# A causal mask on the diagonal squares: from a matmul on the scores to a GpSimd select on the exponentials, with a reordered attention loop

### Which function is being tuned?

```python
s = jnp.einsum('bhqd,bhkd->bhqk', q, k) / math.sqrt(DH)
alibi = slopes[:, None, None] * (i - j)
mask = jnp.triu(jnp.full((T, T), -jnp.inf, dtype=jnp.float32), 1)
s = s + alibi[None] + mask
p = jax.nn.softmax(s, axis=-1)
o = jnp.einsum('bhqk,bhkd->bhqd', p, v).transpose(0, 2, 1, 3).reshape(B, T, E)
return o @ Wp.T
```

### What does the change do?

The mask matmul goes, and with it the constant `mask_col`. In each of the 16 diagonal steps GpSimd waits for the four exponentials, then writes zeros above the diagonal of the first 128 columns of all four heads in one `affine_select` (128 partitions x 4 x 128, f32, in place), and the value matmuls of that step wait for it. In TensorE's loop the ring items of a step are laid before the score and value matmuls and no longer after them.

```diff
+DIAGONAL = [i for i, (g, kb) in enumerate(STEPS) if kb >= TPG * g]
+NDIAG = len(DIAGONAL)
...
+            def mask_probs(n, step):
+
+                g, kb = STEPS[step]
+                off = P * (kb - TPG * g)
+                pool.wait_ge(exped, (n * NSTEP + step + 1) * HPU)
+                carry_wait(n)
+                square = probs[step % 2][:, :, off:off + P]
+                nc.gpsimd.affine_select(out=square, in_=square, compare_op=ALU.is_ge, fill=0.0, base=0,
+                                        pattern=[[0, HPU], [1, P]], channel_multiplier=-1).then_inc(masked, 1)
+
             def unit(n, plan):
-                for kind, ahead, what in flat(plan):
-                    if kind == "max" and what in GROUP_END:
-                        split_neg(n + ahead, GROUP_END.index(what))
+                for step, at in enumerate(plan):
+                    if step in DIAGONAL:
+                        mask_probs(n, step)
+                    for kind, ahead, what in at:
+                        if kind == "max" and what in GROUP_END:
+                            split_neg(n + ahead, GROUP_END.index(what))
...
-                                        q_t[i][0:ROWS_EXP, h, g * GROUP + off:(g + 1) * GROUP], start=True, stop=kb < TPG * g)
-                if kb >= TPG * g:
-                    last = nc.tensor.matmul(score_ps[h][:, off:off + P], ident_b[:], mask_col[:], start=False, stop=True)
+                                        q_t[i][0:ROWS_EXP, h, g * GROUP + off:(g + 1) * GROUP], start=True, stop=True)
...
-                pe.wait_ge(exped, (n * NSTEP + step + 1) * HPU)
+                if kb >= TPG * g:
+
+                    pe.wait_ge(masked, n * NDIAG + DIAGONAL.index(step) + 1)
+                else:
+                    pe.wait_ge(exped, (n * NSTEP + step + 1) * HPU)
...
-                    after = [len(at) * (h + 1) // (HPU + 1) for h in range(HPU)] + [len(at)]
+                    first, rest = min(1, len(at)), max(0, len(at) - 2)
+                    before = [first + rest * h // (HPU - 1) for h in range(HPU)] + [len(at)]
                     done = 0
                     for h in range(HPU + 1):
-                        if h == HPU:
-                            weigh_values(n, i, step)
-                        elif step + 1 < NSTEP:
-                            scores(n, i, step + 1, h)
-                        elif not last:
-                            scores(n + 1, 1 - i, 0, h)
-                        for kind, ahead, what in at[done:after[h]]:
+                        for kind, ahead, what in at[done:before[h]]:
...
-                        done = after[h]
+                        done = before[h]
+                        if h == HPU:
+                            weigh_values(n, i, step)
+                        elif step + 1 < NSTEP:
+                            scores(n, i, step + 1, h)
+                        elif not last:
+                            scores(n + 1, 1 - i, 0, h)
```

More of the change, by code:

```diff
@@ L183, in block_kernel @@
         mask_row = sb("mask_row", [P, GROUP])
-        mask_col = sb("mask_col", [P, P], BF16)
         stats = sb("stats", [P, TILES, 6])
@@ L280, in block_kernel @@
         neg_step, neg_loaded = sem("neg_step"), [sem(f"neg_loaded{g}") for g in range(GROUPS)]
-        scored, exped, valued = sem("scored"), sem("exped"), sem("valued")
+        scored, exped, masked, valued = sem("scored"), sem("exped"), sem("masked"), sem("valued")
         o_copied, o_recip = sem("o_copied"), sem("o_recip")
@@ L436, in _ @@
             nc.gpsimd.memset(mask_row[:], 0.0).then_inc(const_step, 1)
-            nc.gpsimd.memset(mask_col[:], 0.0).then_inc(const_step, 1)
-            pool.wait_ge(const_step, 4)
+            pool.wait_ge(const_step, 3)
             for t in (ident, ident_b):
@@ L445, in _ @@
                                     pattern=[[-1, P]], channel_multiplier=1).then_inc(consts, 1)
-            nc.gpsimd.affine_select(out=mask_col[:], in_=mask_col[:], compare_op=ALU.is_ge, fill=MASKED, base=0,
-                                    pattern=[[1, P]], channel_multiplier=-1).then_inc(consts, 1)
             def x_chain(s, i, step):
@@ L569, in next_bank @@
                 return bank[:, n % 8, :]
-            pe.wait_ge(consts, 4)
+            pe.wait_ge(consts, 3)
             pe.wait_ge(lora_in, 16 * 10)
@@ L1258, in unit @@
                 empty_ring(n, k, i, flat(plan), ring_start(n), ring_slot(n, 0))
-            dve.wait_ge(consts, 4)
+            dve.wait_ge(consts, 3)
             empty_ring(0, 0, 0, LEAD_PLAN[:A_END], 0, 0)
```

### What does the profiler show before the change?

The page is one execution under the profiler, slowest core; times in us unless marked ns, Lnnn a source line. Parts: engine busy times, 40 slices in busy tenths (PEclk is TensorE's granted clock), DMA queues, the critical chain, the costliest instruction groups (busy, mean ns, idle before and its releaser), DMA issues.

```text
span 1394.3 us, 28407 instructions
## 1 busy us (share of the span) xinstructions
PE 1317.6 (95%) x8036; PEld 656.5 (47%) x8036; DVE 1150.4 (83%) x2737; ACT 785.8 (56%) x1684; POOL 227.2 (16%) x314
## 2 busy tenths in 40 slices
PE   6799999799997999999999999999999999999998
PEld 4577777577773333333333333343333333334337
DVE  8989999699998899678978969887878987898603
ACT  1333354254431466666666766676667667666782
POOL 5534344244440000000000000000000000000002
PEclk9999999899997799999999999999999999999999
DMA  6011113711127000160070070043025007000003
GB/s 214 12 36 34 34 34 65 99 34 34 34 45 94 1 2 2 20 76 2 2 95 2 2 92 6 2 59 37 3 33 65 2 2 95 2 2 2 2 1 120
DMA packets 71595, 52.22 MB, mean 37 GB/s; under 512 B 53823, under 2 KB 64855, under 8 KB 71471
## 3 DMA queue, kind: packets, MB, share of 16 engines
q1 hardware_dynamic: 71470, 50.69, 21.6%
HBM read 33.51 MB, written 16.78 MB: 36 GB/s over the span
## 4 chain that ended last, share of the span: by engine, by line
PE 66%; issue 11%; DVE 9%; DMA 6%; POOL 4%; ACT 2%; SPq 0%; DVEq 0%; POOLq 0%; ACTq 0%
PE bank L785 18%; PE bank L737 17%; PE bank L766 15%; PE bank L646 5%; DMA arena<-neg_rows 4%; PE bank L675 3%; DVE chunk_max L1210 3%; PE bank L851 2%; PE bank L639 2%; DMA qk_scratch<-arena 2%; DVE bank L1216 2%; POOL arena L456 2%; PE bank L769 2%; POOL arena L481 1%; PE bank L632 1%
## 5 line engine op out<-in xcount | busy, mean ns | idle before, releaser
L968 ACT ACTIVATE arena<-bank 128x512 f32<-128x512 f32 (+3 forms) x1280 | 592.6, 543 | 302.4 <-PE bank L766 151.1
L1210 DVE TENSOR_REDUCE chunk_max<-bank 128x1 f32<-128x512 f32 x768 | 503.8, 686 | 62.1 <-PE bank L737 56.2
L737 PE MATMUL bank<-arena 99*128 99x512 bf16 (+3 forms) x1280 | 451.5, 361 | 12.3 <-DVE chunk_max L1216 7.8
L766 PE MATMUL bank<-arena 102*128 102x512 bf16 (+3 forms) x1280 | 412.0, 353 | 15.0 <-DMA arena<-neg_rows 9.4
L785 PE MATMUL bank<-arena 128*32 128x512 f32 (+3 forms) x2560 | 303.4, 546 | 1.3 <-ACT o_t L978 1.2
L737 PEld LDWEIGHTS bank<-arena 99*128 99x128 bf16 x1280 | 121.8, 98 | 357.5 <-DVE chunk_max L1210 179.4
L1216 DVE CUSTOM_DVE_ANT_0 bank<-bank,mask_row 128x128 f32<-128x128 f32 (+3 forms) x512 | 249.4, 498 | 28.7 <-PE bank L737 25.1
L766 PEld LDWEIGHTS bank<-arena 102*128 102x128 bf16 x1280 | 125.4, 99 | 106.7 <-ACT arena L968 37.6
L519 POOL CAST neg_parts<-neg_max 128x16 bf16<-128x16 f32 x32 | 8.1, 254 | 828.5 <-DVE neg_max L1226 828.5
L769 PE MATMUL bank<-mask_col,ident_b 128*128 128x128 bf16 x512 | 105.9, 222 | 0.2
L675 PE MATMUL bank<-wd_t,arena 128*128 128x256 f32 x384 | 92.1, 389 | 11.0 <-ACT arena L927 11.0
(11 more groups left out here) (120 smaller groups left out, 1276.8 us busy)
## 6 DMA issues: line engine op xcount, KB each, us to landing
arena<-qk_scratch SPq DMA_DIRECT2D x96, 256.0 KB
qk_scratch<-arena SPq DMA_DIRECT2D x96, 128.0 KB, 1.9
out_dram<-x_all SPq DMA_DIRECT2D x8, 512.0 KB, 2.9
x_all<-in_L_attn_x_dram SPq DMA_DIRECT2D x1, 2304.0 KB, 13.9
x_all<-in_L_attn_x_dram SPq DMA_DIRECT2D x1, 1536.0 KB, 10.3
arena<-neg_rows SPq DMA_DIRECT2D x96, 4.0 KB
arena<-alibi_dram SPq DMA_DIRECT2D x8, 96.0 KB
arena<-in_L_ffn_w_down_dram SPq DMA_DIRECT2D x1, 704.0 KB, 11.5
```

Source lines behind the costliest of these rows:

```text
L737: nc.tensor.matmul(ring_ps[slot][:, 0:keys], q_t[i][0:ROWS_MAX, h, t * P:(t + 1) * P], k_t[i][0:ROWS_MAX, h, c * GROUP:c * GROUP + keys], ...
L766: last = nc.tensor.matmul(score_ps[h][:, off:GROUP], k_t[i][0:ROWS_EXP, h, kb * P:(kb + 1) * P], q_t[i][0:ROWS_EXP, h, g * GROUP + off:(g ...
L968: nc.scalar.activation(probs[step % 2][:, h, off:GROUP], score_ps[h][:, off:GROUP], ACT.Exp).then_inc(exped, 1)
L1210: V.tensor_reduce(dst, ring_ps[slot][:, 0:keys], AX.X, ALU.max).then_inc(ring_taken, 1)
```

### How long did it take before?

| | us |
|---|---|
| median of 3 runs | 1403.73 |
| span of the profiled execution | 1394.3 |
| TensorE busy | 1317.6 (95%) |
| VectorE busy | 1150.4 (83%) |
| ScalarE busy | 785.8 (56%) |
| GpSimd busy | 227.2 (16%) |
| mask matmuls (line 769), 512 of them, busy | 105.9 |
| score matmuls (line 766), 1280 of them, busy | 412.0 |
| value matmuls (line 785), 2560 records, busy | 303.4 |
| maxima matmuls (line 737), 1280 of them, busy | 451.5 |

### What was predicted before the run?

The prediction took TensorE to set the pace in diagonal steps, with VectorE close behind. From 1403.7 us it took 20 for the masks and added 6 for the select, 1389.7, and said 1389 us, range 1373 to 1406.

### Did it help?

New time over old: 1.0135, so slower.

The changed kernel took 1419.47 us (median of 4 runs, 1417.05 to 1424.33) against 1402.35 us for the kernel before in the same rounds: 1.0135 times as long, 95% interval 1.011 to 1.016. It became 1.35% slower, 17.1 us by the two medians and some 19 us by that ratio.

The account below looks back on a forecast made before the run.

Parts of the forecast that it names:

- The worth of the mask matmuls: TensorE, diagonal steps: 512 mask matmuls removed at 0.06 us each, 31 us, of which two thirds arrive, 20 us gained.
- The cost of the select: GpSimd, behind the exponentials: at most 1.17 us fits 1.66 us slack; 4 us lost in first groups, 2 us more allowed.
- The split in GpSimd's queue: Splits of maxima share GpSimd's queue with the select; covered, with the last unit's few ring items, by 2 us.
- the last 2 us: Allowance for the last unit's few ring items to cover the select and for splits of maxima sharing GpSimd's queue.
- the strongest way to the other side: GpSimd blocks on a split awaiting VectorE; selects 0.4 us late on most of 128 diagonal steps, costing 51 us: 1424 us.
- The order of TensorE's items: TensorE's loop: the reordering mostly turns the same cycle of items by one place and is worth nothing by itself.

### Why was the prediction wrong?

The main cause of the measured outcome: GpSimd works off its instructions in order, and in each of the six inner units (1 to 6 of 0 to 7) the select of one of the 40 steps, step 23, stood behind a split of negated maxima that waits for VectorE. It came 3.14 us after its exponentials, TensorE stood for 2.03 us, and behind five of the six stands its clock fell to half (behind four of six in a repeat of the same kernel). With this select queued ahead of that split and nothing else altered, the kernel went from 1.0135 to 1.0006 of the time before, 18 us. The Trainium skill ("PSUM — Partial Sum Buffer", "Engine vs sequencer instructions") says that the queues of ScalarE, VectorE and GpSimd are strict FIFO; the trace agrees, with GpSimd idle for 1.68 us while a select whose data was complete waited in its queue.

The account, each term from one pair of kernels, as shares of the time before (1% is 14 us):

| step | from, to | us |
|---|---|---|
| mask matmuls away, nothing in their place | 1 to 0.9901 | -14 |
| the select, well placed in GpSimd's order | 0.9901 to 0.9930 | +4 |
| TensorE's new order | 0.9930 to 1.0006 | +11 |
| the select of step 23 behind the split | 1.0006 to 1.0135 | +18 |

The 95% interval of a single term is some 3 to 5 us to either side; that of the select alone is not clear of zero.

- The worth of the mask matmuls. The prediction put each at 0.06 us of TensorE, all 512 at 31 us, and let two thirds arrive, 20 us. The 0.06 us are right: with no mask at all narrow steps such as step 37 shortened by 0.24 us, four distances. The share was too high. Without the masks the kernel gained 12.7 us, 41% of 31 (14 us by the ratio). The prediction read its share from one stretch, the diagonal of a unit's last query group, and there the time did arrive: steps 35 to 38 shortened by 0.83 of 0.96 us. In the third group TensorE already waited for VectorE to empty a ring bank; in step 21 that wait grew from 0.37 to 0.60 us, and the step kept its 2.45 us. And in step 10 the wait for the DMA that brings the negated maxima grew, from 9.4 to 13.2 us over the six inner units.
- The cost of the select. The prediction let it take at most 1.17 us in 1.66 us of slack, with 4 us lost in the first groups of the units and 2 us in the last unit and on splits. It took 0.634 us. Well placed, and with TensorE's items in their old order, it cost about 4 us by the times; TensorE waited for it for 0.46 us in the first step of most units and for some 1.9 us in the last unit. As a duration, and in these two places, this step was right.
- The split in GpSimd's queue. The prediction allowed for it within the last 2 us. This is the step that failed: it cost 18 us. The prediction did name such waiting as the strongest way to the other side, at 1424 us, but as 0.4 us on most of 128 steps; in truth it was one step a unit, in six units, with 3.14 us of lateness. That 1424 us lies near the measured 1419 is luck. The kernel held what was needed: its plan puts the split of the next unit's first group behind the last ring item of step 22, and step 23 is a diagonal step.
- The halved clock was not in the prediction. Steps 22 to 24 together took 10.23 us in unit 1, where the clock stayed full, and 11.84 to 13.33 us in units 2 to 6; with the select well placed they took 8.13 us. So 6 x 2.1 = 12.6 us are the stand itself, and the rest of 72.4 - 48.8 = 23.6 us, 11.0 us, lies in the units where the clock fell. The Trainium skill ("TensorE: Matmul & The Clock Gate", Terms) puts the penalty at the throttled time x (1 - K/N), with K/N the granted share of the clock, so a half here; the stretches at half clock in the attention made 44.4 us in the changed kernel and 23.9 us with the select well placed, so by that rule the estimate is 10 us, and the trace agrees. No run held the clock and kept the stand, so this division of the 23.6 us is worked out and not shown by itself.
- The order of TensorE's items. The prediction called it the same cycle turned by one place, worth nothing. That it turns the cycle by one place is right for steps with five items; that this is worth nothing was wrong, and it is the second term that failed. With the masks still done by matmuls it made the kernel 6 us slower, 1.0045, and with the select well placed 11 us. Where it costs, one more item has to find a free ring bank before the value matmuls may start, as in step 29, which went from 3.00 to 3.68 us.

### What carries over to other kernels?

When work moves to an engine that is nearly idle, look at what stands ahead of it in that engine's order and what each of those instructions waits for, not at the engine's busy share: GpSimd was busy for 16% of the span, and one wait a unit ahead of a ready select cost 18 us. It costs only where the pacing engine is due before the wait is over: a select that came 1.5 to 1.7 us late, in step 20, made TensorE wait in none of the first seven units. Put the instruction that the pacing engine needs next ahead of one that waits for a slower engine. Where two engines hand over through a few banks, a long piece of independent work (the value matmuls here) belongs between filling the last bank and needing the next, and matmuls taken away in a step that ends on the other engine only lengthen the wait.

### What did the runs show of the hardware that was not expected?

A stand of 2.03 us in a stretch where TensorE was busy for 1.09 of 3.12 us was followed by 6.8 us at 0.51 of its clock, where it had been granted 0.98 to 1.00 before. The same stand in unit 1 was followed by no drop, and in a repeat of the same kernel four of six were followed by one. Over the six units the place cost 23.6 us for 12.6 us of stands, nearly twice their length. GpSimd's `affine_select` took 292 ns for 128 elements a partition and 634 ns for 512, so four times the elements cost 2.2 times the time.
